# Reordering the token-mixing stage of a fused layer: vector loads, transposes, products, a shared shift, and scratch rows stored by tile

## What was changed

Eight things change, and none alters what is computed.

- The six row vectors of the mixing layer are loaded one after each expert tile from the seventh on, instead of together after the thirteenth.
- `rows_dram` and the read-back of `y_dram` are laid out by tile (row `128 t + p`) instead of by partition (row `8 p + t`), with the matching constants. The constants array is eight columns wider, and these are not read.
- The shifted half of the mix on ACT (`mix_shifted`) is done for one of the two column blocks; DVE does the other.
- DVE's `bdW` products move from behind the first pair's sum to the place where the first norm of the second half waits for its deviation.
- PE's `first_half` is parted: all four transposes of a half first, then the products with the decays; those of the second half come before its transposes.
- On DVE, `low(0)` comes ahead of `centred` of the second half.
- On PE, `value(2)` comes ahead of the transposes of `last_half(1)`; DVE's `gated_value(3)` goes behind two additions.
- The unread products: 11 for 14 at the start of each expert stage, 54 ahead of the first transposes where 8 stood between the halves, and 12 new ones ahead of `squares_in(0)`.

```diff
--- before.py
+++ after.py
@@ -47,7 +47,7 @@
 SOFT = NT * REP
 
 
-SPINS = (14, 18, 20, 8, 40)
+SPINS = (11, 18, 20, 54, 40, 12)
 
 
 def turns_before(i):
@@ -267,7 +267,7 @@
 C_SPARE = C_CHOICE + TOPK * NT
 C_PLACE = C_SPARE + NS
 C_LEFT = C_PLACE + P
-C_ALL = C_LEFT + NT
+C_ALL = C_LEFT + 2 * NT
 CHOICES = TOPK * NT
 
 
@@ -288,11 +288,10 @@
     small[:, C_BEFORE:C_BEFORE + E * E] = (e[None, :] < e[:, None]).ravel()
     small[:, C_SLOT:C_TOKEN] = np.repeat(np.arange(NS), E)
     small[:, C_TOKEN:C_CHOICE] = r[:, None] + P * np.arange(NT)
-    choice = np.arange(CHOICES)
-    small[:, C_CHOICE:C_SPARE] = 1 + T * (choice // NT) + NT * r[:, None] + choice % NT
+    small[:, C_CHOICE:C_SPARE] = 1 + r[:, None] + P * np.arange(CHOICES)
     small[:, C_SPARE:C_PLACE] = 1 + TOPK * T + P * np.arange(NS) + r[:, None]
     small[:, C_PLACE:C_LEFT] = r[None, :]
-    small[:, C_LEFT:] = T - 1 - r[:, None] - P * np.arange(NT)
+    small[:, C_LEFT:C_LEFT + NT] = T - 1 - r[:, None] - P * np.arange(NT)
     return {
         "c_rope": np.ascontiguousarray(rope, np.float32),
         "c_square": np.ascontiguousarray(np.concatenate([ident, mask, before], axis=1)),
@@ -484,8 +483,8 @@
         x_dram = a["L0_attn_x"].rearrange("a (t p) d -> p (a t) d", p=P)
         out_dram = out.rearrange("a (t p) d -> p (a t) d", p=P)
         xsave = xsave_dram.rearrange("(t p) d -> p t d", p=P)
-        rows_tiles = rows_dram.rearrange("(p t) d -> p t d", t=NT)
-        y_choices = y_dram[0:TOPK * T].rearrange("(k p t) d -> k p t d", k=TOPK, t=NT)
+        rows_tiles = rows_dram.rearrange("(t p) d -> p t d", p=P)
+        y_choices = y_dram[0:TOPK * T].rearrange("(k t p) d -> k p t d", k=TOPK, p=P)
         wq_d = a["L0_ffn_wq"].rearrange("(c p) (g n) -> p c g n", p=P, g=KVH)
         wk_d = a["L0_ffn_wk"].rearrange("(c p) (g n) -> p c g n", p=P, g=KVH)
         wv_d = a["L0_ffn_wv"].rearrange("(c p) n -> p c n", p=P)
@@ -599,8 +598,8 @@
 
             def mixing_weights():
 
-                sp.wait_ge(S["ys_ready"], 13)
                 for n, name in enumerate(("ln1_g", "ln1_b", "ln2_g", "ln2_b", "bo", "time_decay")):
+                    sp.wait_ge(S["ys_ready"], 7 + n)
                     sp.dma_start(rows[:, n, :], a["L0_attn_" + name].rearrange("(a d) -> a d", a=1)
                                  .broadcast_to([P, D])).then_inc(S["rows_in"], 16)
                 ck_dram, cv_dram = chunks("L0_attn_Wck"), chunks("L0_attn_Wcv")
@@ -990,11 +989,10 @@
 
             def mix_shifted(half):
 
+                place = slice(half * HALF, (half + 1) * HALF)
                 act.wait_ge(S["xT_edge"], 1)
-                act.wait_ge(S["xT_taken"], DC * (half + 1))
-                for c in range(DC):
-                    place = slice(half * HALF, (half + 1) * HALF)
-                    act.activation(mixT[:, c, place], xT[:, c, place], ACT.Copy, scale=keep[:, c:c + 1]).then_inc(S["mix_half"], 1)
+                act.wait_ge(S["xT_taken"], DC * half + 1)
+                act.activation(mixT[:, 0, place], xT[:, 0, place], ACT.Copy, scale=keep[:, 0:1]).then_inc(S["mix_half"], 1)
 
             def gates(n):
                 act.wait_ge(S["r_done"], n + 1)
@@ -1431,8 +1429,12 @@
             def mix(half):
 
                 place, next_place = slice(half * HALF, (half + 1) * HALF), slice(1 + half * HALF, 1 + (half + 1) * HALF)
-                for c in range(DC):
-                    dve.wait_ge(S["mix_half"], DC * half + c + 1)
+                for c in (1, 0):
+                    dve.wait_ge(S["xT_taken"], DC * half + c + 1)
+                    if c == 0:
+                        dve.wait_ge(S["mix_half"], half + 1)
+                    else:
+                        link(dve.tensor_scalar(mixT[:, c, place], xT[:, c, place], keep[:, c:c + 1], None, ALU.mult))
                     last = dve.scalar_tensor_tensor(out=mixT[:, c, place], in0=xT[:, c, next_place], scalar=cols[:, c, TF:TF + 1],
                                                     in1=mixT[:, c, place], op0=ALU.mult, op1=ALU.add)
                 last.then_inc(S["mix_ready"], 1)
@@ -1517,10 +1519,6 @@
                     dve.tensor_tensor(x[:, 2 * n:2 * n + 2, :], x[:, 2 * n:2 * n + 2, :], h[:, 2 * n:2 * n + 2, :], ALU.add)
 
                 combine(0, 0)
-                dve.wait_ge(S["decsum_ps"], 1)
-                for c in range(DC):
-                    dve.scalar_tensor_tensor(out=bdW[:, c, :], in0=ps[:, 2, 0:D], scalar=cols[:, c, TMB:TMB + 1], in1=Wv[:, c, :],
-                                             op0=ALU.mult, op1=ALU.mult)
                 outer_moments(0)
                 combine(0, 1)
                 outer_moments(1)
@@ -1538,6 +1536,10 @@
                 invert(OUTER, 1, a1, 2)
                 shift(OUTER, 1)
                 b1 = affine(OUTER, 1, 1, 1)
+                dve.wait_ge(S["decsum_ps"], 1)
+                for c in range(DC):
+                    dve.scalar_tensor_tensor(out=bdW[:, c, :], in0=ps[:, 2, 0:D], scalar=cols[:, c, TMB:TMB + 1], in1=Wv[:, c, :],
+                                             op0=ALU.mult, op1=ALU.mult)
                 invert(FIRST_NORM, 1, b1)
                 shift(FIRST_NORM, 1)
                 mix(0)
@@ -1573,8 +1575,8 @@
                 dve.wait_ge(S["r_used"], 4)
                 moments(INNER, h, range(4, NT))
                 c1 = spread(INNER, 1)
+                low(0)
                 step = centred(INNER, h, 2, range(4, NT))
-                low(0)
                 squares(0)
                 invert(INNER, 1, c1)
                 dve.wait_ge(S["dve_step"], step)
@@ -1587,9 +1589,9 @@
                 gated_value(1)
                 low(1)
                 gated_value(2)
-                gated_value(3)
                 add_h(2)
                 add_h(3)
+                gated_value(3)
                 squares(1)
                 for n in range(4, NT):
                     last = gated_value(n)
@@ -1833,11 +1835,15 @@
                                          start=(c == 0), stop=(c == DC - 1))
                 last.then_inc(S["r_done"], 1)
 
-            def first_half(half):
+            def turn_half(half):
                 for t in range(4 * half, 4 * half + 4):
                     last = turn_normed(t, t, 4 + 2 * half)
-                    if t % 4 == 3:
-                        last.then_inc(S["z_turned"], 1)
+                last.then_inc(S["z_turned"], 1)
+
+            def decayed(half):
+
+                for t in range(4 * half, 4 * half + 4):
+                    pe.wait_ge(S["z_ready"], t + 1)
                     for c in range(DC):
                         last = pe.matmul(ps[:, c, 0:D], y[:, t, c * P:(c + 1) * P], decT[:, t, :], start=(t == 0), stop=(t == NT - 1))
                 return last
@@ -1886,9 +1892,11 @@
                 for t in range(NT):
                     last = pe.matmul(ps[:, 2, 0:D], ones[:], decT[:, t, :], start=(t == 0), stop=(t == NT - 1))
                 last.then_inc(S["decsum_ps"], 1)
-                first_half(0)
                 spin(SPINS[3], 3)
-                first_half(1).then_inc(S["m_done"], 1)
+                turn_half(0)
+                decayed(0)
+                decayed(1).then_inc(S["m_done"], 1)
+                turn_half(1)
                 gates(0)
                 pe.wait_ge(S["z_sum"], 1)
                 for k in range(DC):
@@ -1907,12 +1915,13 @@
                 pe.wait_ge(S["r_ready"], 2)
                 last_half(0)
                 pe.wait_ge(S["wk_low"], 5)
+                spin(SPINS[5], 0)
                 squares_in(0)
                 value(0)
                 value(1)
+                value(2)
                 pe.wait_ge(S["cr_sig"], 4)
                 last_half(1)
-                value(2)
                 value(3)
                 squares_in(1)
                 for n in range(4, NT):
```

## What the kernel has to compute

```python
# x: [1, 1024, 256]; every sum below is float32
x = x + 0.5 * ffn(layernorm(x))          # attention (16 heads, 4 kv heads) + MoE (8 experts, top 2)
x = x + attn(layernorm(x))               # the token-mixing layer
x = x + 0.5 * ffn(layernorm(x))

def attn(x):                             # T = 1024, H = 256
    xln = ln(ln(x, ln1_g, ln1_b), tm_g, tm_b)
    mix = xln * time_first + shift(xln) * (1.0 - time_first)
    r = sigmoid(mix @ Wr)
    dec = exp(time_decay[None, :] * (T - 1 - arange(T))[:, None])
    vmix = einsum('bth,th->bh', xln @ Wv, dec)
    x2 = x + r * (vmix @ Wo + bo)
    xc = ln(ln(x2, ln2_g, ln2_b), cm_g, cm_b)
    kc = square(relu(shift(xc) @ Wck))   # 256 -> 1024
    return x2 + sigmoid(xc @ Wcr) * (kc @ Wcv)
```

## Where the time went without the edit

| what | value |
|---|---|
| time, median of 3 runs | 1265.64 us (1265.47 to 1267.07) |
| profiled execution, its own time | 1261.89 us |
| span of the profile | 1260.1 us |
| PE, PEld, DVE, ACT, POOL busy | 1158.2, 972.9, 941.4, 800.5, 568.7 us |
| chain that ended last, by engine | PE 43%, DVE 5%, ACT 2%, issue 1%, POOL 1%, DMA 1% |

### Its profile

One profiled execution on the slowest core, in us unless ns is written; L12 is line 12 of the kernel. 1 busy time (PEld: TensorE's weight loads), 2 busy tenths in 40 slices (PEclk: granted clock), 3 DMA queues, 4 the chain that ended last, 5 costly groups with the idle time before them and its releaser, 6 DMA issues.

```text
span 1260.1 us, 18765 instructions
## 1 busy us (share of the span) xinstructions
PE 1158.2 (92%) x6520; PEld 972.9 (77%) x6520; DVE 941.4 (75%) x1998; ACT 800.5 (64%) x1575; POOL 568.7 (45%) x421
## 2 busy tenths in 40 slices
PE   4899999999999899992989789999999999889994
PEld 3788888888888478781669578888888888758883
DVE  6777887887887777667677777787787788677773
ACT  5666676666665377674555666666666666457773
POOL 3666666666620034430001375765775660015551
PEclk9999999999999999996989999999999999999997
DMA  4100100100015611242100200010010010741113
GB/s 136 38 1 1 39 1 1 38 1 1 2 51 194 232 39 54 68 143 76 55 1 1 71 1 1 2 38 1 5 34 1 1 51 1 261 174 55 50 52 121
DMA packets 45100, 65.90 MB, mean 52 GB/s; under 512 B 5840, under 2 KB 28368, under 8 KB 44880
## 3 DMA queue, kind: packets, MB, share of 16 engines
q1 hardware_dynamic: 40016, 50.55, 12.5%
q0 software_dynamic: 4416, 12.06, 3.1%
q10 hardware_dynamic: 576, 2.10, 0.4%
HBM read 54.47 MB, written 10.22 MB: 51 GB/s over the span
## 4 chain that ended last, share of the span: by engine, by line
PE 43%; DVE 5%; ACT 2%; issue 1%; POOL 1%; DMA 1%; SPq 0%; DVEq 0%; ACTq 0%; POOLq 0%
PE ps L1634 11%; PE ps L1636 10%; PE ps L1635 10%; PE ps L1704 5%; PE ps L1785 3%; PE ps L1773 1%; PE ps L1842 1%; DVE stats L1385 1%; PE ps L1615 0%; DVE h L1218 0%; DMA mixT<-y_dram 0%; PE ps L1756 0%; ACT probs L811 0%; DVE probs L1417 0%; DVE ps L1196 0%
## 5 line engine op out<-in xcount | busy, mean ns | idle before, releaser
L811 ACT ACTIVATE probs<-ps,negmax 128x128 f32<-128x128 f32 (+7 forms) x256 | 189.8, 742 | 89.2 <-DVE negmax L1196 86.0
L817 ACT ACTIVATE probsT<-ps 128x512 fp32r<-128x512 f32 x288 | 170.5, 598 | 110.3 <-PE ps L1704 108.6
L1202 DVE TENSOR_TENSOR probsT<-ps,probsT 128x512 fp32r<-128x512 f32 x288 | 196.0, 685 | 45.5 <-ACT probsT L817 44.1
L1196 DVE CUSTOM_DVE_ANT_0 ps<-ps,causal 128x128 f32<-128x128 f32 (+7 forms) x256 | 193.4, 761 | 28.0 <-PE ps L1636 26.3
L687 POOL TENSOR_TENSOR crossed<-crossed,rope 128x512 f32<-128x512 f32 x70 | 90.7, 1296 | 189.2 <-ACT crossed L797 189.1
L1704 PE MATMUL ps<-square,probs 128*128 128x128 f32 x1152 | 170.5, 273 | 5.7 <-ACT probs L811 5.3
L1704 PEld LDWEIGHTS ps<-square,probs 128*128 128x128 f32 x1152 | 141.0, 140 | 34.4 <-issue 4.2
L734 POOL DMA_INDIRECT xs<-rows_dram,token_of x46 | 68.8, 1496 | 182.4 <-DMA rows_dram<-probs 158.1
L1309 DVE TENSOR_TENSOR parts<-experts,parts 128x1024 fp32r<-128x1024 f32 x92 | 112.4, 1225 | 51.0 <-ACT parts L861 50.5
L1218 DVE SCALAR_TENSOR_TENSOR h<-ps,rowinv,h 128x256 f32<-128x256 f32 x256 | 123.5, 483 | 35.2 <-PE ps L1636 26.5
L1634 PE MATMUL ps<-keysT,queriesT 128*128 128x512 f32 (+4 forms) x384 | 141.6, 369 | 3.3 <-DVE straight L1172 1.4
(11 more groups left out here) (258 smaller groups left out, 2840.0 us busy)
## 6 DMA issues: line engine op xcount, KB each, us to landing
experts<-in_L_ffn_w_dram SPq DMA_DIRECT2D x48, 512.0 KB, 7.6
w_in<-in_L_ffn_wq_dram SPq DMA_DIRECT2D x8, 512.0 KB, 4.0
wo_in<-in_L_ffn_wo_dram SPq DMA_DIRECT2D x8, 512.0 KB, 5.9
rows_dram<-probs ACTq DMA_DIRECT2D x4, 512.0 KB, 7.2
probs<-y_dram SPq DMA_DIRECT2D x8, 256.0 KB, 4.4
mixT<-y_dram SPq DMA_DIRECT2D x8, 256.0 KB, 5.3
probs<-in_L_attn_x_dram SPq DMA_DIRECT2D x2, 512.0 KB, 5.2
w_in<-in_L_ffn_wk_dram SPq DMA_DIRECT2D x8, 128.0 KB, 4.7
```

What stands on the lines that cost most here:

```text
L811: act.activation(probs[:, i % 2, k, 0:w], ps[:, 2 * slot_n:2 * slot_n + 2, :].rearrange("p b n -> p (b n)")[:, at:at + w], ACT.Exp, bias=n ...
L817: act.activation(probsT[:, m % 3, 0, :], ps[:, 4 + m % 2, :], ACT.Copy).then_inc(S["probsT_high"], 1)
L1196: dve.tensor_tensor_reduce(out=row, in0=row, in1=causal[:, T - w:T], scale=-1.0, scalar=LARGEST, op0=ALU.add, op1=ALU.min, accum_out=negma ...
L1202: dve.tensor_tensor(probsT[:, m % 3, 1, :], ps[:, 4 + m % 2, :], probsT[:, m % 3, 0, :].bitcast(F32), ALU.subtract).then_inc(S["probsT_low ...
```

## Forecast, written ahead of the run

No engine was to be the limit for long: the chain alternates between DVE's moments, ACT's norms and PE's transposes. Savings of 6.1 + 1.2 + 2.7 + 0.7 = 10.7 us against 1265.6 gave 1255.0 us, range 1251.5 to 1259.0.

## On the chip

Change in run time: -1.4%.

| | before | after |
|---|---|---|
| median of the timed runs | 1265.56 us (1259.19 to 1267.07) | 1247.20 us (1246.81 to 1247.63) |
| ratio, estimated from all timed runs | | 0.9862, 95% interval 0.9837 to 0.9888 |
| profiled execution, its own time | 1261.89 us | 1247.63 us |
| span of the profile | 1260.1 us | 1245.8 us |

The change is faster by 18.4 us (of the two medians), beyond the predicted range (1251.5 to 1259.0). The two profiles differ by 14.3 us.

The account below looks back on a forecast made before the run.

Parts of the forecast that it names:

- the gates: Mixing stage: bdW products moved, transposes ahead of decay products, one shifted product off ACT; gates reached 6.1 us sooner.
- the clock: PE at squares_in in the mixing stage: twelve unread products keep the full clock instead of 1.2 GHz, saving 2.7 us.
- The layout: Scratch rows by tile: 1 KB reads at 340 GB/s, no less than the 2 KB reads; nothing added to the sum.
- the order: Mixing stage, moved work: gates sooner 6.1 us, squares_in started earlier 1.2, value(2) ahead of slow transposes 0.7.
- centring behind `low(0)`, squares started sooner: Mixing stage, second part: low(0) no longer waits for 1.67 us of centring, so squares_in starts 1.2 us earlier.
- `value(2)` ahead of the slow transposes: Mixing stage on PE: value(2) placed before the slow transposes saves 0.7 us.
- The bdW part: Mixing stage on DVE: 2.02 us wait for decay sums and 0.87 of bdW leave the path, saving 2.9 us.
- the 32 decay products: Mixing stage on PE: all 32 still need 6.9 us at the full clock, so the gates gain 6.1 us in all.
- the 54 unread products: Ahead of the first transposes on PE: 11.9 us of work ending some 3.5 us before them; the clock should hold.
- The rival that forecast 1269.3 us: Row stores in 1 KB pieces take twice 7.2 us, delaying both expert stages; 14.4 us come back; slower had chance 0.03.

## Looking back

### Why the prediction was wrong

The sign was right. The forecast was 1255.0 us, 10.7 us faster; the kernel took 1247.20, 18.4 us faster. The step that failed is one that the sum does not have: it has no term for the row-vector loads. Two terms that it has were also mis-sized, the gates and the clock.

Four medians, the first three taken beside each other on one chip, part the gain in order:

| kernel | median | step |
|---|---|---|
| old kernel | 1264.95 us | |
| old kernel with the row-vector loads spread | 1260.15 us | -4.80 |
| changed kernel with its unread products of the mixing stage numbered as in the old one (8 and none, for 54 and 12) | 1251.55 us | -8.60 |
| changed kernel, measured apart | 1247.20 us | -4.35 |

The middle step is the new order together with the new layout of the scratch rows and 11 unread products for 14 ahead of the experts. The layout put back alone into the changed kernel gave 1247.54 us on the same chip, 0.34 more than its median; and from the first gather to the first expert output it took 17.10 us with 14 and with 11 products, in traces with the same layout. So nearly all of the 8.6 us is the order. The forecast had 8.0 for the order (6.1, 1.2 and 0.7), 2.7 for the clock and nothing for the loads.

**Main cause of the outcome: the reordered mixing stage.** It is the largest part, 8.6 of 18.4 us, and with the 12 unread products ahead of the squares most of it. From the last expert output to the end of the mixing stage the kernel before took 125.98 us and the changed one 114.84 us, 11.14 less, where the forecast had 10.7. That the sum comes so near is in part luck, as its terms miss in both directions (u is the vector that the gates are multiplied with):

| step of the prediction | forecast | measured in the two profiles |
|---|---|---|
| gates reached sooner (`bdW` products out of DVE's way, transposes ahead of decay products, half of the shift on DVE) | 6.1 | 5.40 (u at 47.66, then 42.26 us after the last expert output) |
| centring behind `low(0)`, squares started sooner | 1.2 | 2.15 (u to `squares_in`: 20.32, then 18.17) |
| clock at `squares_in` (squared products of the first half) | 2.7 | 2.58 (its 48 products: 13.94, then 11.36) |
| `value(2)` ahead of the slow transposes | 0.7 | 1.00 (first value product to the second half's squares: 13.48, then 12.48) |

The bdW part alone came as read: from the first sum to the first transpose DVE's chain took 22.24 us before and 19.46 after, 2.78 less, where 2.9 was forecast. In the first row of the table 0.64 us is not the reordering: the first sum of expert outputs started 6.63 us after the last output, for 7.27 before. This goes with the layout of the scratch rows, which the prediction put at nothing: 6.63 to 6.77 us in five traces with rows by tile, 7.27 to 8.00 in three with rows by partition. So the new order gave 4.76 of the 6.1 us forecast for the gates. A part of what is short lies in the 32 decay products, which the prediction had at the full clock in 6.9 us and which took 7.97.

**The step that failed: the row-vector loads, for which the prediction has no term.** The change spreads them over six expert tiles, and the prediction does not speak of it. Each is a vector of 1 KB read 128 times, once for each partition, and six went out together. In the old trace the gather of an expert tile that was issued between them landed in 7.9 us (median 3.5), TensorE waited 2.44 us for it and then worked at its lower clock for a while, so one expert interval was 9.70 us and the next 5.66, instead of 5.19. With only the burst put back into the changed kernel it took 1251.35 us, 4.15 more; with only the loads spread in the old kernel it took 1260.15, 4.8 less than the old kernel on the same chip. The time of 1251.35 us is the change without this step, and lies 0.15 us outside the range's lower bound. In both kernels with the burst the gather is the 17th of its stage; in the six traces without the burst, or with distinct rows, no gather of this stage took over 4.7 us. The interval was to be seen before: in the columns of the old timeline the expert outputs tick at 5.19 us and miss once, just after the loads.

What makes this burst costly is the re-reading, not its bytes: with five of the six loads reading 128 different kilobytes each, in the same burst (the row vectors then hold other numbers), the kernel took 1247.51 us and no gather was late. The Trainium skill, page "DMA: Bandwidth & Descriptors", section "Issuing engines are not separate DMA queues", says that transfers started from the sync, scalar or gpsimd engine run on the same 16 DMA engines and interleave. The traces agree: loads sent by SP delayed a gather sent by GpSimd to 7.9 us. The Trainium skill, same page, section "Rules for kernel authors", says that the source of a DMA may repeat, as in a broadcast. It may, and the traces give the price here: a packet of the six loads took 98 ns on average with the repeated rows and 59 with distinct ones, and the last packet started 8.9 us after the first load was issued, against 5.7.

**A smaller step that failed: the 54 unread products.** The prediction had them hold TensorE's clock until the first transposes, because the clock had fallen about 4.8 us after the last work in the old trace. In the changed trace it fell about 3.6 us after them (they end at 586.6 us, and the window from 590.0 to 590.5 has a clock of 0.72), and the two windows of 2 us from 590 have 0.55 and 0.59 (1.2 GHz for most of them), while the transposes and the first decay products ran. So the fall met the first transposes, which started at 589.86 us. With 8 in their place the kernel took 1247.73 us, as good as equal: there the clock was at 0.50 from 586 to 594 us, and u came 42.43 us after the last expert output against 42.26. The prediction had the clock held; it was not, and the decay products took 7.97 us for the 6.9 forecast.

**The 12 unread products.** With 8 ahead of the first transposes and none ahead of the squares the kernel took 1251.55 us (1249.15 to 1255.35), with 8 and 12 it took 1247.73 (1246.49 to 1248.48); the 12 make the difference of 3.8 us. The two traces are 3.1 us apart. They place 1.4 in the mixing stage (116.47 against 115.06 us), where the first squares ran at the lower clock without the 12; 1.3 between there and the first output of the second expert stage (440.80 against 439.48), where the window from 688 to 692 us has a clock of 0.50 without the 12 and 1.00 with them; and most of the rest behind. So the 2.7 that the prediction read off the squares (2.58 between the old and the changed trace) is not the whole effect of these products on the time. That the later difference of the clock comes from the 12 is not shown.

**The layout was neutral in the time, as forecast.** With the rows back by partition the kernel took 1247.54 us. Inside, it moved two things against each other. The stores of the rows land later by tile (8.3 against 7.2 us) and the first gather starts 1.06 us later, but the first expert output came at 452.30 us, against 452.53 before; and the first sum of expert outputs started 0.64 us sooner after the last of them. The rival that forecast 1269.3 us would have needed stores twice as long.

**What stays open.** The old kernel's profiled execution took 1261.89 us, 3.7 below its timed median, so the two profiles differ by 14.3 us where the medians differ by 18.4. The old kernel's executions spread over 9 us (25 in all, 1259.19 to 1268.44), those of the changed one over less than 1 us, but these are four only. Most of the old spread goes with the burst: with the loads spread, ten executions lay within 2.9 us (1258.46 to 1261.35), and fourteen of the old kernel beside them within 8.5. In these fourteen the mean granted clock was 0.974 to 0.975 in the three fastest and 0.966 to 0.968 in the four slowest. Why the burst costs more in some executions than in others was not tested.

Two executions also differ where their code does not. The first expert output came at 449.65 to 450.38 us in three traces and at 452.29 to 452.53 in five; the three have a clock of 1.00 from 20 to 30 us and the five 0.83. The second attention stage, to the first output of the second expert stage, took 436.9 to 440.8 us in eight traces, with the granted clock falling at different moments. With the burst put back the profiled execution took 4.0 us more than the changed kernel's, but stage by stage this is 5.1 more in the first expert stage, 2.4 more in the mixing stage, and less elsewhere. So a difference of 2 us in one stage of two traces can be the execution and not the edit, and the small terms above are no surer than that.

No run puts the old order of the mixing stage back alone, nor a single one of its moves. Nor was the 12-product set tried alone with none ahead of the transposes, or a burst with fewer loads.

### What to carry to other kernels

Before pricing only what a diff reorders, look for the one interval that is out of step in a periodic stage: here one of 22 was 9.70 instead of 5.19 us, and a wait moved by a few tiles took it away. Spread loads that read one row many times: six in a burst held up a gather on the path here, to 7.9 us for a median of 3.5, and six as large from distinct rows did not. Do not count on unread products to hold the clock over a wait: 12 that ended at the dense stretch behind them were worth 3.8 us here, and 54 that ended 3.2 us ahead of theirs were worth nothing that could be measured. A run with few of them tells which case it is.

### What the runs showed of the hardware that was not expected

- Six broadcasts of one kilobyte to 128 partitions, issued within 2.4 us, occupied the DMA engines longer than loads of the same size that read distinct rows in five of six: 98 ns for a packet of 1 KB on average (83 in the old kernel) against 59, and 8.9 us (8.7) against 5.7 from the first issue to the start of the last packet. In the fullest window of 2 us with the broadcasts the share was 1.02 at 100 GB/s.
- The clock of TensorE fell about 3.6 us after its last dense work in one trace and about 4.8 us in another, so an idle time that was safe in one trace was not in the next.
- A wait of 2.4 us in a dense stage cost about 5.0 us in all: in the old trace two intervals of 9.70 and 5.66 us for 5.19 each, and in the trace with the burst put back into the changed kernel one of 10.23, where the eight products after the wait took 3.67 us instead of 1.9, mostly at the lower clock.
